# Four graph layers on one core: the first layer's transposed input by block transfers and VectorE, loops written out, and another order

## What was changed

The transposed input of layer L0 no longer comes from TensorE. Eight more transfers a batch bring x from DRAM into `x_blocks`, in runs of 32 columns (128 bytes), so that each 32x32 block lies where its transpose belongs; VectorE's `transpose`, which turns each 32x32 block in place, writes the two halves of `XT`. There is one `x_blocks` for both slots, so a slot's transfers wait until the other slot's blocks are turned. The loops of all engines are written out in Python, so that all wait values are constants. The small `mark()` memsets on VectorE are gone. The table of the order is another one throughout; its first lines and the place of `load` are shown.

```diff
     HALF = [
...
-        ("ending", "L1.2", "hT1"), ("middle", "L0", "zs0"), ("ending", "L1.2", "f102"), ("middle", "L0", "zs1"),
-        ("ending", "L1.2", "f103 f200"), ("middle", "L0", "mx0 mx1"), ("ending", "L1.2", "ha0 ha1"),
+        ("ending", "L1.2", "hT1"), ("middle", "L0", "zs0"), ("ending", "L1.2", "ha0 f102"),
+        ("middle", "L0", "zs1 mx0"), ("ending", "L1.2", "f103 f200"), ("middle", "L0", "exp0 mx1"),
...
-        ("ending", "L3", "sr1"), ("middle", "L1.1", "agg0"), ("ending", "L3", "ex3 uT0 uT1 ex4 uT2 load uT3"),
...
+        ("ending", "L3", "load sq5 ex17 ex18 ex19 ex20"), ("middle", "L1.1", "f202"),
...
-        ("starting", "L0", "masks xT"), ("middle", "L1.2", "agg0 agg1 sum0"), ("starting", "L0", "v0"),
-        ("middle", "L1.2", "norm0"),
+        ("middle", "L1.2", "pT0 pT1"), ("ending", "L3", "ysum1 norm0 norm1 proj1"), ("starting", "L0", "masks"),
+        ("middle", "L1.2", "pT2 pT3 agg0"), ("starting", "L0", "xT"), ("middle", "L1.2", "sum0 agg1 norm0"),
+        ("starting", "L0", "v0"),
     ]
...
+        x_blocks = sb("x_blocks", [P, DC, N])
...
+        blocks_in = signal("blocks_in", [("L0", DC * HPC * 16)])
+        x_turned = signal("x_turned", [("L0", DC)])
...
-        uses = [("xT L0", DC), ("v L0", NT), ("bc L0", 1), ("pT L0", NT)]
+        uses = [("v L0", NT), ("bc L0", 1), ("pT L0", NT)]
...
+            def load_blocks(s, it):
+                here = x[it.times(SLOTS, s)].rearrange("(a i) (c g j) -> c g i a j", i=DK, g=HPC, j=DK)
+                for c in range(DC):
+                    for g in range(HPC):
+                        sp.dma_start(x_blocks[g * DK:(g + 1) * DK, c, :].rearrange("i (a j) -> i a j", j=DK), here[c, g])\
+                            .then_inc(blocks_in.sems[s], 16)
...
+            load_blocks(0, Batch(0, 0))
             load_x(0, Batch(0, 0))
             load("L0", w0_sb[:, :, 0:D], w0.rearrange("(c p) n -> p c n", p=P))
...
+            sp.wait_ge(x_turned.sems[0], x_turned.value(Batch(0, 0), "L0", DC - 1))
+            hold(sp, "sync")
+            load_blocks(1, Batch(0, 0))
...
                 load_x(s, it.next())
+                sp.wait_ge(x_turned.sems[1 - s], x_turned.value(it.next() if s else it, "L0", DC - 1))
+                hold(sp, "sync")
+                load_blocks(s, it.next())
...
-            with sp.Fori(0, PAIRS - 1) as it:
+            for it in range(PAIRS - 1):
                 walk(it, to_a, stages)
                 walk(it + 1, to_b, stages)
...
-            def mark():
-
-                at = next(places)
-                dve.memset(marked[:, at:at + 1], 0.0)
...
+            def blocks_turned_in(s, it, key):
+                dve.wait_ge(x_in.sems[s], x_in.value(it, "L0", 15))
+                hold(dve)
+                dve.wait_ge(blocks_in.sems[s], blocks_in.value(it, "L0", DC * HPC * 16 - 1))
+                hold(dve)
+                for c in range(DC):
+                    dve.transpose(XT[s][:, c, :], x_blocks[:, c, :]).then_inc(x_turned.sems[s], 1)
...
             def xT(half):
                 def stage(s, it, key):
-                    if key == "L0":
-                        pe.wait_ge(x_in.sems[s], x_in.value(it, "L0", 15))
-                        transpose_tiles(s, it, "xT L0", HX[s], range(NT))
-                    else:
...
             def wait_transposed(s, it, key, half):
+                if key == "L0":
+                    pe.wait_ge(x_turned.sems[s], x_turned.value(it, "L0", DC - 1))
+                    return
```

More of the change, by code:

```diff
@@ L1 @@
 from contextlib import ExitStack
-import itertools
 import concourse.bass as bass
@@ L336, in build @@
         x1_shifted = signal("x1_shifted", [("L1", 1)])
-        marked = sb("marked", [P, 32], BF16)
         def hold(eng, name="vector"):
@@ L566, in _ @@
             walk_opening(opening, stages, wait_weights)
-            with pool.Fori(0, PAIRS - 1) as it:
+            for it in range(PAIRS - 1):
                 walk(it, to_a, stages)
@@ L627, in wait_weights @@
                     dve.wait_ge(folded[key], N_FOLDED[key])
-            places = itertools.cycle(range(32))
-            def mark():
-                at = next(places)
-                dve.memset(marked[:, at:at + 1], 0.0)
             dve.wait_ge(consts, N_CONSTS)
@@ L654, in make_masks @@
                 dve.wait_ge(masked.sems[s], masked.value(it, "L0", 2))
+            def blocks_turned_in(s, it, key):
[5 more added lines that the diff above has]
+                    dve.transpose(XT[s][:, c, :], x_blocks[:, c, :]).then_inc(x_turned.sems[s], 1)
             def x_transposed(half):
                 def stage(s, it, key):
-                    cols = slice(0, N) if half is None else slice(half * HN, (half + 1) * HN)
-                    u = Use(s, it, f"xT {key}" if half is None else f"xT{half} {key}", 1)
+                    cols = slice(half * HN, (half + 1) * HN)
+                    u = Use(s, it, f"xT{half} {key}", 1)
                     dve.wait_ge(u.filled, u.turn)
@@ L669, in stage @@
                     dve.wait_ge(normed.sems[s], normed.value(it, L1K[l - 1] + " x" if l else MADE_BY[key], half))
-                    mark()
                     for t in tiles(half):
@@ L935, in after_proj @@
                 return stage
-            stages = {"masks": make_masks, "xT": x_transposed(None), "xT0": x_transposed(0), "xT1": x_transposed(1),
+            stages = {"masks": make_masks, "xT": blocks_turned_in, "xT0": x_transposed(0), "xT1": x_transposed(1),
                       "sx0": scores_of_rows(0), "sx1": scores_of_rows(1), "zs0": masked_targets(0), "zs1": masked_targets(1), "mx0": masked_max(0), "mx1": masked_max(1),
@@ L949, in _ @@
             walk_opening(opening, stages, wait_weights)
-            with dve.Fori(0, PAIRS - 1) as it:
+            for it in range(PAIRS - 1):
                 walk(it, to_a, stages)
@@ L963, in stage @@
                 def stage(s, it, key):
-                    cols = slice(0, N) if half is None else slice(half * HN, (half + 1) * HN)
-                    u = Use(s, it, f"xT {key}" if half is None else f"xT{half} {key}", 0)
+                    cols = slice(half * HN, (half + 1) * HN)
+                    u = Use(s, it, f"xT{half} {key}", 0)
                     act.wait_ge(u.filled, u.turn)
@@ L1084, in rden_copied @@
                 act.activation(chunks(R[s][:])[:, 1, HN:N], use.bank[:, 0:HN], ACT.Copy).then_inc(use.evacuated, 1)
-            stages = {"xT": x_transposed(None), "xT0": x_transposed(0), "xT1": x_transposed(1),
+            stages = {"xT0": x_transposed(0), "xT1": x_transposed(1),
                       "v0": projected(0), "v1": projected(1), "zs0": rectified_part(0), "zs1": rectified_part(1),
@@ L1096, in _ @@
             walk_opening(opening, stages, wait_weights)
-            with act.Fori(0, PAIRS - 1) as it:
+            for it in range(PAIRS - 1):
                 walk(it, to_a, stages)
@@ L1130, in stage @@
                 def stage(s, it, key):
-                    if key == "L0":
-                        pe.wait_ge(x_in.sems[s], x_in.value(it, "L0", 15))
-                        transpose_tiles(s, it, "xT L0", HX[s], range(NT))
-                    else:
-                        fill_in_ahead(s, it, f"xT{half} {key}", f"xT{half}", key)
-                        pe.wait_ge(normed.sems[s], normed.value(it, MADE_BY[key], half))
-                        transpose_tiles(s, it, f"xT{half} {key}", X1[s], tiles(half))
+                    fill_in_ahead(s, it, f"xT{half} {key}", f"xT{half}", key)
+                    pe.wait_ge(normed.sems[s], normed.value(it, MADE_BY[key], half))
+                    transpose_tiles(s, it, f"xT{half} {key}", X1[s], tiles(half))
                 return stage
             def wait_transposed(s, it, key, half):
+                if key == "L0":
+                    pe.wait_ge(x_turned.sems[s], x_turned.value(it, "L0", DC - 1))
+                    return
                 for c in range(DC):
-                    u = Use(s, it, f"xT {key}" if key == "L0" else f"xT{half} {key}", c)
+                    u = Use(s, it, f"xT{half} {key}", c)
                     pe.wait_ge(u.evacuated, u.turn + 1)
@@ L1334, in proj @@
                 return stage
-            stages = {"xT": xT(None), "xT0": xT(0), "xT1": xT(1), "v0": project_v(0), "v1": project_v(1),
+            stages = {"xT0": xT(0), "xT1": xT(1), "v0": project_v(0), "v1": project_v(1),
                       "bc": broadcast, "agg0": agg(0), "agg1": agg(1),
@@ L1347, in _ @@
             walk_opening(opening, stages, wait_weights)
-            with pe.Fori(0, PAIRS - 1) as it:
+            for it in range(PAIRS - 1):
                 walk(it, to_a, stages)
```

## The program it belongs to

```python
# x (16, 512, 256) f32, adj (16, 512, 512) int32
x = layernorm(x + L0(x, adj))   # graph attention: hidden = x @ w; masked softmax; elu(attn @ hidden)
x = layernorm(x + L1(x, adj))   # three layers: attention on x itself, layernorm, 256-1024-256 gelu FFN, layernorm
x = layernorm(x + L2(x, adj))   # graph attention that keeps the 16 largest weights of a row
x = layernorm(x + L3(x, adj))   # eight-head attention, relu, @ Wo

def L0(features, graph, w, a1, a2):
    hidden = jnp.einsum('bni,io->bno', features, w)
    e = leaky_relu(hidden @ a1 + swapaxes(hidden @ a2, 1, 2), 0.1)
    attn = softmax(where(graph == 0, -1e9, e), axis=-1)
    return elu(jnp.einsum('bij,bjo->bio', attn, hidden))
```

## The kernel as it stood

| | |
|---|---|
| median of 3 runs | 3469.51 us (3466.64 to 3474.24) |
| the profiled execution | 3471.65 us, span in the trace 3469.9 us |
| PE (TensorE) busy | 3168.8 us, 91% |
| DVE (VectorE) busy | 2490.8 us, 72% |
| ACT (ScalarE) busy | 2143.3 us, 62% |
| POOL (GpSimd) busy | 739.3 us, 21% |
| TensorE's granted clock | 0.976 of full speed over the span |
| DMA | 39,413 packets, 40.40 MB, mean 12 GB/s |
| a load of x for one batch | 512 KB, 3.9 us from issue to landing |

### One profiled run, no edit

The page is one execution under the profiler, slowest core; times in us unless marked ns, Lnnn a source line. Parts: engine busy times, 40 slices in busy tenths (PEclk is TensorE's granted clock), DMA queues, the critical chain, the costliest instruction groups (busy, mean ns, idle before and its releaser), DMA issues.

```text
span 3469.9 us, 59779 instructions
## 1 busy us (share of the span) xinstructions
PE 3168.8 (91%) x18688; PEld 2526.4 (73%) x18688; DVE 2490.8 (72%) x8197; ACT 2143.3 (62%) x4255; POOL 739.3 (21%) x1049
## 2 busy tenths in 40 slices
PE   5699999999999999999998999999999999999976
PEld 4577777777777777777777778677777777778664
DVE  4567787777767777687767867777687767777765
ACT  3356656665666756656666666757656666566634
POOL 1221221222221221221222221221221212221210
PEclk8899999999999999999999999999999999999989
DMA  6000000000000000000000000000000000000000
GB/s 153 0 1 13 7 13 8 2 12 7 13 8 7 7 7 13 8 13 8 1 13 8 13 7 7 7 8 13 7 13 8 1 13 7 13 8 1 1 7 7
DMA packets 39413, 40.40 MB, mean 12 GB/s; under 512 B 6704, under 2 KB 37680, under 8 KB 39088
## 3 DMA queue, kind: packets, MB, share of 16 engines
q1 hardware_dynamic: 30640, 27.94, 2.8%
q0 software_dynamic: 8448, 8.39, 1.7%
HBM read 36.33 MB, written 8.39 MB: 13 GB/s over the span
## 4 chain that ended last, share of the span: by engine, by line
issue 42%; PE 39%; DVE 9%; POOL 9%; ACT 1%; POOLq 0%; DMA 0%; DVEq 0%; SPq 0%; ACTq 0%
PE work L1223 8%; PE acc L1237 7%; PE acc L1199 5%; POOL rstd L501 4%; PE acc L1272 3%; PE acc L1284 3%; PE work L1284 3%; PE acc L1303 3%; POOL R L509 2%; POOL R L513 2%; PE work L1252 2%; PE work L1155 1%; DVE T L673 1%; PE work L1184 1%; DVE T L690 1%
## 5 line engine op out<-in xcount | busy, mean ns | idle before, releaser
L501 POOL TENSOR_TENSOR rstd<-var_eps,minus_half 128x2 f32<-128x2 f32 x320 | 226.2, 707 | 2578.2 <-DVE var_eps L781 2578.2
L1223 PE MATMUL work<-XT,w_sb 128*128 128x256 f32 x3072 | 732.5, 384 | 31.5 <-DVE XT L829 16.1
L1237 PE MATMUL acc<-w_sb,gT 128*128 128x256 f32 x3072 | 720.1, 380 | 0.0
L1223 PEld LDWEIGHTS work<-XT,w_sb 128*128 128x128 f32 x3072 | 559.5, 190 | 161.9 <-ACT gT L1038 41.5
L1237 PEld LDWEIGHTS acc<-w_sb,gT 128*128 128x128 f32 x3072 | 575.1, 190 | 96.9 <-issue 22.8
L1038 ACT ACTIVATE gT<-work,b_sb 128x256 f32<-128x256 f32 x768 | 343.2, 471 | 212.4 <-PE work L1223 206.8
L1199 PE MATMUL acc<-X,PT 128*128 128x256 f32 x1536 | 368.2, 395 | 3.4 <-ACT PT L1006 0.9
L1199 PEld LDWEIGHTS acc<-X,PT 128*128 128x128 f32 x1536 | 295.4, 197 | 76.9 <-issue 25.1
L1056 ACT ACTIVATE T<-T,head_min 128x512 f32<-128x512 f32 x256 | 182.3, 713 | 117.7 <-DVE head_min L882 117.1
L772 DVE BATCH_NORM_STATS2 stats<-R 128x6 f32<-128x256 f32 x640 | 240.9, 418 | 11.0
L1199 PE MATMUL acc<-V,PT 128*128 128x256 f32 x1024 | 237.3, 385 | 4.5 <-ACT PT L1006 3.4
(11 more groups left out here) (151 smaller groups left out, 5771.6 us busy)
## 6 DMA issues: line engine op xcount, KB each, us to landing
HX<-in_x SPq DMA_DIRECT2D x16, 512.0 KB, 3.9
pos<-in_adj POOLq DMA_DIRECT2D x16, 512.0 KB, 5.6
out<-X SPq DMA_DIRECT2D x32, 256.0 KB, 2.1
w_sb<-in_L_gnn_W SPq DMA_DIRECT2D x6, 1024.0 KB, 9.5
awr_sb<-in_L_gnn_attn_w SPq DMA_DIRECT2D x3, 256.0 KB, 8.2
g_sb<-in_L_gnn_g SPq DMA_DIRECT2D x6, 128.0 KB, 6.9
c_sb<-in_L_gnn_beta SPq DMA_DIRECT2D x3, 128.0 KB, 4.4
gT<-in_L_gnn_b SPq DMA_DIRECT2D x3, 128.0 KB, 6.0
```

Source lines behind the costliest of these rows:

```text
L501: pool.tensor_tensor(rstd[s][:, half_rows(half)], var_eps[s][:, half_rows(half)], minus_half[:], ALU.pow)\
L1223: last = pe.matmul(u.bank[:, 0:HN], w1_sb[:, l, c, f * P:(f + 1) * P], XT[s][:, c, half * HN:(half + 1) * HN], start=(c == 0), stop=(c == ...
L1237: last = pe.matmul(acc[s][half][:, i, :], gT[s][:, f, i * P:(i + 1) * P], w2_sb[:, l, f, :], start=(f == 0 and i == 0), stop=(f == FC - 1) ...
```

## A guess before measuring

TensorE, busy 91% of the span, was taken to bound the steady work. 3469.5 - 14 (transposes) - 8 (loops) - 5 (marks, register work) + 8 (start) - 3 (order) gave about 3447 us, range 3415 to 3477.

## Measured

Run time went up by 0.82%.

The kernel became slower: 3498.55 us median (3497.61 to 3500.05) against 3469.24 us before on the same chip, a ratio of 1.0082, 95% interval 1.0070 to 1.0094. That is 29 us more; 22 us less had been forecast.

What follows compares the result with a forecast made beforehand.

Steps and rivals of the forecast that it cites:

- the term for the new order: The new order of stages on all engines could go either way; 3 us of gain was allowed.
- TensorE's eight transposes a batch: Eight 128x128 transposes leave TensorE each batch, 0.87 us of issue time each group, sixteen batches: 14 us of gain.
- The loops: Without loops, TensorE's six pauses at the turn of the loop, 8.4 us together, should go: 8 us of gain.
- The 5 us for marks and shorter register work: Dropping VectorE's marks and loop-counter register work behind waits shortens some chains TensorE waits on: 5 us of gain allowed.
- Matmuls follow one another closely: On TensorE, busy 91% of the span, matmuls run closely, so what leaves its stream shortens the run.
- The start: In the opening, small block packets stand ahead of x and the first weights: TensorE begins 8 us later, net.
- VectorE's cost of the turns: VectorE trades one 0.69 us copy for two block turns of about the same each; idle time covers 0.7 us more a batch.
- The way to the other side: Opening delayed 20 us or more, block turns ahead of VectorE work TensorE needs, 2 us a batch: near 3490 us; slower 0.16.

## Review

### Why the prediction was wrong

The forecast was 3447 us, 22 us under before; the kernel took 3498.55 us, 29 us over. The step that failed worst was the term for the new order, put at 3 us of gain with little to base it on. With the new order alone the kernel before took 3514.38 us, 43 us more. With everything but the new order it took 3471.87 us, level with before. **The main cause of the slowdown is the new order, and in it where GpSimd's affine passes stand.** They run at the same time as VectorE's norm and score passes on the path to TensorE, which then take 1.55 us in place of 0.73 for two norm passes, and 0.94 in place of 0.41 us for a score pass. TensorE waited 1.45 us ahead of the last layer's q projection and 1.33 us ahead of an attention's broadcast, once a batch. With GpSimd's stages alone put back where the old order has them, these two waits shrank by 25 us over the run and the kernel took 3479.40 us (ratio to before 1.0024 against 1.0082), which is 20 of the 28 us that the order costs with the block turns in. Of the rest, 5 us lie in the last 355 us of the profiled run, at a lower granted clock; 2 us lie in the running batches.

The other terms, one by one:

- TensorE's eight transposes a batch, 16 x 0.87 = 14 us of gain. The price was right as issue time (the eight in question begin at 593.94 us in the kernel before, the next matmul at 594.81), and the claim that it lies on the path was wrong with the old order: with block turns, written-out loops and the old order, TensorE waited 1.08 us in each of fourteen batches for the turns. With the turns moved ahead of the masks that wait went, 0.91 us of waiting for the other slot's norm came in its place, and the kernel took 3468.26 us, only 3.6 us less. "Matmuls follow one another closely" hid that some of them filled the time of a chain on other engines. In the new order TensorE waits for the turns at the start only. The kernel after (3498.55 us) is 16 us under the one with the new order alone (3514.38 us). If the loops are worth 7 us there as well and the start costs 8, some 16 us are left for the transposes, about what was forecast for them. That is an estimate by subtraction; the transposes weren't tried alone in the new order.
- The loops, 8 us of gain: right. Written out alone they gave 7 us, 3464.36 us, and the pause at the turn of the loop is gone.
- The 5 us for marks and shorter register work: not seen. The written-out loops gave no more than their pauses; the marks weren't tried alone.
- The start, 8 us later: right in size, the first milestone moved by 8.1 us. The reason was half wrong. It was put down to 13 us of small packets at 51 ns; the added packets took 15 ns each. What holds the start up is the issue of the eight transfers, 7.47 us of the one queue, with the first weights behind them: VectorE began to fold these at 18.22 us, against 11.21 before. With the blocks behind the weights the kernel took 3494.86 us, 4 us less.
- VectorE's cost of the turns: 1.30 us for two, as taken.
- The way to the other side was named as the new order putting VectorE's turns ahead of work that TensorE waits for, and a start 20 us later, 3490 us with 16% for slower. That the order could make it slower was right, but not how: the block turns cost TensorE no wait in the new order after the start, and the pair that collides is GpSimd and VectorE.

What the diff would have shown beforehand: the new table moves the stages `ha0`, `ha1`, `xa0` and `xa1`, which are GpSimd's alone, away from the norms that they follow. `ha1` of layer L1.0 went from behind `norm1` to just ahead of the last graph layer's `norm1`. The traces place its passes over the norm and score passes there.

### What to carry to other kernels

When an order of stages changes, look at the stages of the engines off the bottleneck first: where a GpSimd pass falls beside VectorE work that the bottleneck waits for, both can stretch; here a VectorE pass of 0.4 us took twice as long. Work taken from the bottleneck engine gains only where the next thing in its stream is ready that much earlier, so before it is priced, look at what the next few instructions wait for. Change an order on its own and time it on its own: here the parts of one change came to -7 us (loops), 0 to -16 (transposes, the 16 an estimate), +8 (start) and +28 (order).

### What the runs showed of the hardware

- VectorE and GpSimd stretch each other. A score pass with two inputs in SBUF took 0.94 us beside a GpSimd multiply or add and 0.41 or 0.42 us without one, and the two passes of GpSimd took 1.86 us beside them (1.56 beside the norm passes; 1.42 and 1.47 in the run with the old order). Over the whole run the norm passes into `X` took 503 ns on average after and 410 with GpSimd's stages put back, while those into `HX` went the other way, 560 and 589 ns: the overlap moved as well as shrank, and what counts is whether TensorE waits behind it.

```profile
L798 DVE TENSOR_SCALAR X<-R,mean_var,rstd 128x256 f32<-128x256 f32 x256 | 118.3, 503 | 35.7 <-POOL rstd L518 33.1 <-issue 0.3 <-DVE T L708 0.2
```

```profile
L796 DVE TENSOR_SCALAR X<-R,mean_var,rstd 128x256 f32<-128x256 f32 x256 | 94.0, 410 | 35.7 <-POOL rstd L516 33.1 <-DVE T L706 0.5 <-issue 0.3
```

  The Trainium skill, "SBUF — State Buffer", section "SBUF: two separate sides", says that the two engines share one pair of SBUF ports as an exclusive lock: a GpSimd instruction, or one of VectorE in a two-port mode or with two SBUF inputs beside a GpSimd read, gets the pair for its whole length if it starts first, and the other engine waits. The trace agrees for the score passes: 0.94 us would be a pass of 0.41 us and a wait of 0.53 us, less than one of GpSimd's passes, which take half of the 1.42 us. That the lock is the cause wasn't tested by itself.
- A 32x32 block turn of 128x512 f32 elements took 0.65 to 0.69 us on VectorE, the same as a plain copy of that size.
- Transfers in runs of 128 bytes were cheap for the DMA engines (15 ns a packet of added work) and dear for the queue that issues them: at the start eight transfers of 64 KB took 7.47 us to issue, in the running batches 5.0 us, against 0.38 to 0.44 us for one of 512 KB in long runs that nothing held up.
- Written-out code was fetched without a cost that these runs could show: with its loops alone written out the kernel executed 53,937 instructions and, at 3464.36 us, was the fastest of the series.
